# Strided tiles of rows in a sparse graph attention kernel: 303 chunks of edges for 321

### Which function is being tuned?

```python
# x: (8192, 128) f32, adj: (8192, 8192) int32; P(adj[i, j] = 1) = 4 * w[i] * w[j] / 8192, w ~ (1 + i) ** -0.5, mean 1
for l in range(4):
    h = relu(layernorm(x))
    hw = h @ W[l]                                   # 128 x 128; layer 3 has four heads of 32
    e = leaky_relu((hw @ a_src)[:, None] + (hw @ a_dst)[None, :])
    att = softmax(where(adj > 0, e, -9e15), axis=1) # layer 2 drops weights under 1e-4 and scales by the degree
    y = att @ hw
    x = x + (y if l < 2 else elu(hw + y) if l == 2 else elu(y))
```

### Which lines change?

Rows 0 to 2047 stay in tiles of 128 consecutive rows. From row 2048 to 3583 tile t (16 to 27) takes every 12th row, from 3584 on tile t (28 to 63) takes every 36th. Each of the 12 tiles gets 4 chunks and each of the 36 gets 3, where before tiles 16 to 20 had 5, tiles 21 to 40 had 4 and the others 3. All transfers of rows (adjacency, x, the tables, the output) follow the new order by their access patterns, x is loaded in three transfers for one, and tiles 16 to 23 are now in units of four, so that there are 25 units for 27. The dense branch gets the same order (its edits are left out below).

```diff
@@ -37,8 +37,31 @@
 
 
 
+MIXED = [(16, 28), (28, 64)]
+
+
+def mix_of(t):
+    return next(((lo, hi) for lo, hi in MIXED if lo <= t < hi), None)
+
+
+def tile_rows(t):
+    if mix_of(t) is None:
+        return range(t * P, (t + 1) * P)
+    lo, hi = mix_of(t)
+    return range(lo * P + t - lo, hi * P, hi - lo)
+
+
+def of_tiles(rows, t, n):
+
+    if mix_of(t) is None:
+        return rows[t * P:(t + n) * P, :].rearrange("(a p) c -> p a c", p=P)
+    lo, hi = mix_of(t)
+    return rows[lo * P:hi * P, :].rearrange("(p a) c -> p a c", a=hi - lo)[:, t - lo:t - lo + n, :]
+
+
+
 def tile_chunks(t):
-    for first, chunks in ((41, 3), (21, 4), (13, 5), (9, 6), (6, 7), (5, 8), (4, 9), (3, 10), (2, 12), (1, 15)):
+    for first, chunks in ((28, 3), (16, 4), (13, 5), (9, 6), (6, 7), (5, 8), (4, 9), (3, 10), (2, 12), (1, 15)):
         if t >= first:
             return chunks
     return HUB_CHUNKS[0] + HUB_CHUNKS[1]
@@ -47,7 +70,7 @@
 
 def tile_edges(t):
     root = [(1 + i) ** -0.5 for i in range(N)]
-    mean = 0.000488281 * N * sum(root[t * P:(t + 1) * P]) * N / sum(root)
+    mean = 0.000488281 * N * sum(root[i] for i in tile_rows(t)) * N / sum(root)
     need = mean + 4.5 * mean ** 0.5 + 4
     return min(-(-int(need + 1) // 16) * 16, P * tile_chunks(t))
 
@@ -190,7 +213,7 @@
         return range(at, at + CHUNKS[self.tiles[i]])
 
 
-GROUPING = [[t] for t in range(8)] + [[t, t + 1] for t in range(8, 24, 2)] + [list(range(t, t + 4)) for t in range(24, 60, 4)] + [[60, 61], [62, 63]]
+GROUPING = [[t] for t in range(8)] + [[t, t + 1] for t in range(8, 16, 2)] + [list(range(t, t + 4)) for t in range(16, 60, 4)] + [[60, 61], [62, 63]]
 UNITS = [Unit(u, tiles) for u, tiles in enumerate(GROUPING)]
 NU = len(UNITS)
 MOST = max(unit.chunks for unit in UNITS[1:])
@@ -771,7 +794,7 @@
                         .then_inc(s_adj_loaded[m % 3], 16)
                     return
                 t = max(i - 1, 0)
-                sp.dma_start(into, adj[t * P:(t + 1) * P, half * (N // 2):(half + 1) * (N // 2)])\
+                sp.dma_start(into, of_tiles(adj, t, 1)[:, 0, half * (N // 2):(half + 1) * (N // 2)])\
                     .then_inc(s_adj_loaded[m % 3], 16)
 
             def save_block(b):
@@ -783,7 +806,7 @@
 
             def save_table(l, quad):
                 sp.wait_ge(s_h_sb, quad + l * QUADS + 1)
-                sp.dma_start(tables[l][2 + quad * 4 * P:2 + (quad + 1) * 4 * P, :].rearrange("(a p) c -> p a c", p=P),
+                sp.dma_start(of_tiles(tables[l][2:N + 2, :], quad * 4, 4),
                              hs[:, quad * 4:(quad + 1) * 4, 0:WIDE[l]]).then_inc(s_table, 16)
 
             def save_mean(l):
@@ -793,7 +816,8 @@
 
             load_half(0, 0)
             load_half(1, 0)
-            sp.dma_start(xs[:, :, :], x.rearrange("(t p) f -> p t f", p=P)).then_inc(s_x_loaded, 16)
+            for lo, hi in [(0, MIXED[0][0])] + MIXED:
+                sp.dma_start(xs[:, lo:hi, :], of_tiles(x, lo, hi - lo)).then_inc(s_x_loaded, 16)
             load_half(1, 1)
             sp.wait_ge(s_fixed, 1)
             for l in range(LAYERS):
@@ -831,8 +855,7 @@
             def save_x(unit):
                 sp.wait_ge(*x_ready(3, unit.u))
                 t0, n = unit.tiles[0], len(unit.tiles)
-                sp.dma_start(out[t0 * P:(t0 + n) * P, :].rearrange("(a p) c -> p a c", p=P),
-                             xs[:, t0:t0 + n, :]).then_inc(s_out, 16)
+                sp.dma_start(of_tiles(out, t0, n), xs[:, t0:t0 + n, :]).then_inc(s_out, 16)
 
             sp.wait_ge(s_fixed_rows, 16 * LAYERS)
             sp.wait_ge(s_flag, 1)
...
@@ -1629,7 +1663,7 @@
                         node_add(dve, 0, i // 4 - 1)
                         node_split(dve, 0, i // 4 - 1)
                     if i // 4 < QUADS:
-                        node_stats(dve, 0, i // 4, (s_x_loaded, 16))
+                        node_stats(dve, 0, i // 4, (s_x_loaded, 16 * (1 + len(MIXED))))
             mean_begin(dve, 0)
             mean_keep(dve, 0, 0)
...
```

More of the change, by code:

```diff
@@ L865, in _, with dense_rows, rows_of_tile @@
                 for l in range(LAYERS):
-                    def dense_rows(t):
+                    def dense_rows(t, mix):
+                        def rows_of_tile(a):
+                            if mix is None:
+                                return a[bass.ds(t * P, P), :]
+                            lo, hi = mix
+                            return a[lo * P:hi * P, :].rearrange("(p a) c -> p a c", a=hi - lo)[:, bass.ds(t - lo, 1), :]
                         n = t + l * TILES
@@ L872, in dense_rows @@
                         sp.nop(nofuse=True)
-                        sp.dma_start(adj_row[:, :], adj[bass.ds(t * P, P), :]).then_inc(s_adj_tile, 16)
+                        sp.dma_start(adj_row[:, :] if mix is None else adj_row[:, :].unsqueeze(1), rows_of_tile(adj)).then_inc(s_adj_tile, 16)
                         if l == 3:
@@ L876, in dense_rows @@
                             sp.nop(nofuse=True)
-                            sp.dma_start(out[bass.ds(t * P, P), :], xs[:, t, :]).then_inc(s_out, 16)
-                    over_tiles(sp, dense_rows)
+                            sp.dma_start(rows_of_tile(out), xs[:, t, :] if mix is None else xs[:, bass.ds(t, 1), :]).then_inc(s_out, 16)
+                    dense_rows(0, None)
+                    with sp.Fori(1, MIXED[0][0]) as t:
+                        dense_rows(t, None)
+                    for lo, hi in MIXED:
+                        with sp.Fori(lo, hi) as t:
+                            dense_rows(t, (lo, hi))
                 sp.wait_ge(s_out, 16 * TILES)
@@ L1886, in front @@
                         dve.wait_ge(s_dscore, n - 1)
-                    nc.vector.tensor_scalar(m, adj_row[:, g * 512:(g + 1) * 512], 0.0, -UNIT, ALU.is_le, ALU.mult)\
+                    group_cols = adj_row[:, g * 512:(g + 1) * 512]
+                    if mix_of(g * BANK):
+                        lo, hi = mix_of(g * BANK)
+                        group_cols = adj_row[:, lo * P:hi * P].rearrange("p (j a) -> p a j", a=hi - lo)[:, g * BANK - lo:g * BANK - lo + BANK, :]
+                        m = m.rearrange("p (a j) -> p a j", j=P)
+                    nc.vector.tensor_scalar(m, group_cols, 0.0, -UNIT, ALU.is_le, ALU.mult)\
                         .then_inc(s_adj_tile_mask, 1)
@@ L1891, in front @@
                     dve.nop(nofuse=True)
-                    nc.vector.tensor_tensor_reduce(out=scores[:, g * 512:(g + 1) * 512], in0=D[par][:, :], in1=m,
+                    nc.vector.tensor_tensor_reduce(out=scores[:, g * 512:(g + 1) * 512], in0=D[par][:, :], in1=mask[:, par * 512:par * 512 + 512],
                                                    scale=1.0, scalar=FLOOR, op0=ALU.add, op1=ALU.max,
```

### What does the profiler show before the change?

How to read it: one execution, slowest core, us unless ns; L and a number is a source line. 1 busy time by engine, 2 the same in 40 slices (tenths; PEclk the granted TensorE clock), 3 DMA queues, 4 the chain that set the end, 5 groups by cost and what they waited for, 6 DMA issues and landing times.

```text
span 2604.5 us, 58121 instructions
## 1 busy us (share of the span) xinstructions
PE 1392.4 (53%) x22696; PEld 1281.2 (49%) x22696; DVE 1693.5 (65%) x5375; ACT 979.7 (38%) x2108; POOL 1641.8 (63%) x2085
## 2 busy tenths in 40 slices
PE   0266544444444264556435556635786884556355
PEld 0265544444443164446435545625676773545355
DVE  6979999999998253545424445633775774676456
ACT  5568788888886111212201112211222231122122
POOL 1166565554545677777377777647777744777774
PEclk9999999999999975666655656655555556677566
DMA  8579999999996344444334444524444442445443
GB/s 299 222 298 381 368 393 397 399 405 391 410 393 251 107 117 122 116 107 118 110 78 128 103 114 113 130 72 106 106 123 111 118 116 70 106 115 139 112 123 86
DMA packets 166118, 493.12 MB, mean 189 GB/s; under 512 B 32056, under 2 KB 102288, under 8 KB 148432
## 3 DMA queue, kind: packets, MB, share of 16 engines
q1 hardware_dynamic: 120192, 400.90, 41.8%
q0 software_dynamic: 45648, 88.46, 15.8%
HBM read 445.69 MB, written 43.55 MB: 188 GB/s over the span
## 4 chain that ended last, share of the span: by engine, by line
POOL 45%; issue 18%; DVE 11%; DMA 10%; PE 9%; ACT 6%; SPq 1%; DVEq 0%; ACTq 0%; POOLq 0%
POOL arena L995 42%; DVE arena L1601 5%; DMA arena<-in_adj 5%; ACT arena L1305 4%; DMA owner_dram<-arena 3%; PE AG L1040 3%; PE AG L1177 2%; PE PT L1040 1%; POOL arena L941 1%; POOL arena L961 1%; DMA arena<-table,columns 1%; DVE arena L1836 1%; PE HN L644 1%; DVE stats L592 1%; PE ZT L644 1%
## 5 line engine op out<-in xcount | busy, mean ns | idle before, releaser
L995 POOL DMA_INDIRECT arena<-table,columns x1284 | 1215.0, 946 | 519.9 <-issue 396.4
L1601 DVE FIND_INDEX8 arena<-ones,arena 128x8 uint32<-128x136 bf16 (+15 forms) x592 | 635.4, 1080 | 0.0
L1177 PE MATMUL AG<-arena 128*128 128x129 f32 (+2 forms) x2568 | 549.7, 387 | 96.9 <-DVE arena L1836 95.9
L1177 PEld LDWEIGHTS AG<-arena 128*128 128x128 f32 x2568 | 491.7, 287 | 107.2 <-DVE arena L1836 106.7
L1305 ACT ACTIVATE arena<-arena 128x896 bf16<-128x896 int32 (+17 forms) x656 | 511.6, 861 | 55.3 <-DMA arena<-in_adj 44.6
L1699 DVE TENSOR_TENSOR arena<-PT,arena 128x768 bf16<-128x768 f32 (+8 forms) x78 | 72.5, 929 | 344.3 <-DMA arena<-table,columns 344.3
L961 POOL TENSOR_SCALAR arena<-iota_row,arena 128x128 bf16<-128x128 f32 x321 | 187.5, 601 | 171.6 <-DMA owner_dram<-arena 165.8
L1119 PE MATMUL D<-slot_mask,ident_b 128*128 128x16 bf16 (+3 forms) x252 | 48.4, 192 | 420.4 <-issue 404.8
L1383 ACT ACTIVATE arena<-arena 128x1536 f32<-128x1536 bf16 (+9 forms) x116 | 160.1, 1384 | 229.4 <-PE AG L1177 229.4
L1119 PEld LDWEIGHTS D<-slot_mask,ident_b 128*128 128x128 bf16 x252 | 27.3, 108 | 434.3 <-issue 434.2
L1040 PE MATMUL AG<-arena 128*128 128x3 bf16 x5808 | 167.7, 167 | 76.6 <-issue 41.6
(11 more groups left out here) (176 smaller groups left out, 2257.4 us busy)
## 6 DMA issues: line engine op xcount, KB each, us to landing
arena<-in_adj SPq DMA_DIRECT2D x128, 2048.0 KB, 11.3
arena<-table,columns POOLq DMA_INDIRECT x1284, 2.6
table<-hs SPq DMA_DIRECT2D x48, 270.0 KB
arena<-turned_dram SPq DMA_DIRECT2D x24, 384.0 KB
arena<-owner_dram SPq DMA_DIRECT2D x24, 384.0 KB
arena<-turned_dram SPq DMA_DIRECT2D x16, 512.0 KB
arena<-owner_dram SPq DMA_DIRECT2D x16, 512.0 KB
arena<-turned_dram SPq DMA_DIRECT2D x16, 320.0 KB
```

The lines of the kernel that those rows point to most:

```text
L995: pool.indirect_dma_start(out=rows[0:n, c, :], out_offset=None, in_=tables[l], in_offset=bass.IndirectOffsetOnAxis(ap=columns[0:n, unit.ch ...
L1177: op = nc.tensor.matmul(AG[:, 256 * (t % 4):256 * (t % 4) + wide], turned32[n % 2][:, (c - first) * P:(c - first + 1) * P], rows[:, c, 0:w ...
L1601: op = nc.vector.max_index(where[:, i % 2, r, :], ones[:, 0:8], flags[i % 2][:, places[r]:places[r] + bounds[r + 1] - bounds[r] + 8])
```

### How fast was the old version?

| what | value |
|---|---|
| time, median of 3 | 2600.12 us (2599.92 to 2603.57) |
| the profiled execution, its own time | 2606.21 us |
| its span, first to last instruction | 2604.5 us |
| busy share PE / DVE / ACT / POOL | 53% / 65% / 38% / 63% |
| mean granted TensorE clock | 0.754 of full |
| first and last gather start | 852.7 us, 2579.7 us |
| chain that ended last, by engine | POOL 45%, issue 18%, DVE 11%, DMA 10%, PE 9%, ACT 6% |

### Did it help?

The kernel now needs 3.6% less time.

The changed kernel takes 2509.38 us (median of 4, 2505.07 to 2510.27) against 2601.85 us (median of 4) for the kernel before: a ratio of 0.9644, 95% interval 0.963 to 0.9658, or 92.5 us less. The profiled execution took 2508.72 us with a span of 2505.5 us.

What follows compares the result with a forecast made beforehand. The prediction took GpSimd's indirect gathers to bound the four layers, with DMA and VectorE busy in list building. 89 us from gathers plus 5 from the building stage made 94: 2600 - 94 = 2506 us, range 2492 to 2522.

Steps and rivals of the forecast that it cites:

- the term for the gathers: Four layers: 72 gathers fewer, 18 chunks per layer, at 1.25 us each; 89 us after the short ones.
- the term for the building stage: First 853 us, building the lists: 5 us gained, about 3 from less to save, perhaps 2 from x.
- A gather costs 1.25 us on the path: Four layers, GpSimd: 0.946 us per gather plus 0.305 us between two; VectorE and TensorE wait for gathers.
- 72 gathers less are 89 us: Four layers: 90 us at 1.25 us each, less about 1 us for layer 0's short gathers, 0.87 against 0.95.
- The three waits for the next layer's table: Layer ends: 122.9 us in three stretches hangs on the last, unchanged units and stays.
- The tail behind the last gather: End of the kernel: hangs on the last, unchanged units and stays.
- room in the ring: GpSimd's gathers: no new ring wait, as 16-chunk units exist already and the ring holds 70 chunks or more.
- The building stage gains 5 us: First 853 us: VectorE's searches stay; about 3 us from less to save, perhaps 2 from longer x pieces.
- The 2 us for x: First 60 us: x in 6 and 18 KB pieces instead of 512 B for three quarters, perhaps 2 us.
- The term of the 18 chunks: Building stage: 18 x 64 KB less to save, 1.2 MB, about 3 us if DMA ends the waits.
- Rows 384 KB or 1.1 MB apart could read more slowly: Adjacency loads: a fifth slower on 48 of 64 tiles adds about 120 us, giving 2626 us; slower 0.03.

### Why the prediction came out right, and where its terms were off

The forecast was 2506 us with a range of 2492 to 2522; measured were 2509.4 us, 92.5 us less than before where the forecast had 94. The main cause is the number of indirect gathers, 1212 for 1284. GpSimd issues one per chunk, back to back, every 1.25 us, and the other engines' work in a layer waits for them. The kernel before, with 72 gathers left out and all other work of its 321 chunks kept, ran at 0.9668 of its time (2518.6 us); the whole change ran at 0.9644 (2509.4 us); the new order of rows with the old 321 chunks ran at 0.9988 (2599.2 us). That the sum came so close is partly luck: the term for the gathers was 5 us too high, and the term for the building stage, the first 853 us, about as much too low.

Two lines from the page of the kernel before, VectorE's longest wait and the gathers' way from issue to landing:

```profile
L1699 DVE TENSOR_TENSOR arena<-PT,arena 128x768 bf16<-128x768 f32 (+8 forms) x78 | 72.5, 929 | 344.3 <-DMA arena<-table,columns 344.3
...
arena<-table,columns POOLq DMA_INDIRECT x1284, 2.6
```

- *A gather costs 1.25 us on the path, and VectorE and TensorE wait for it*: right. VectorE stood 344.3 us before this one operation, for gathered rows. With 72 gathers left out but TensorE's and VectorE's work kept, the stretches of gathers lost 86.5 us, 1.20 us for each (the 18 left out per layer were all short ones). That a gather is paid nearly by the instruction, not by the row, shows within the profile before: one of 32 rows takes 0.87 us and one of 128 rows 0.95. The Trainium skill, on its page "Perfetto Trace Analysis", section "DMA Instruction — SWDGE (GPSIMD)", says that the recorded time of such an instruction ends when its descriptors are generated and not when the data has moved; the trace agrees, with 0.95 us for the instruction and 2.6 us from issue to landing.
- *72 gathers less are 89 us, as only some in layer 0 are short ones*: too high by 5 us. Short gathers are in every layer, not in layer 0 alone: 35 or 36 of the 321 in each layer fetched fewer than 128 rows, at a mean of 1.215 us from start to start against 1.2555. The equal tiles fill their chunks, so per layer 32 short gathers went and 14 full ones came: 32 x 1.215 - 14 x 1.2555 = 21.3 us, 85 us for four layers. Measured were 84.0, with the full ones 1.0 ns slower from start to start in the changed kernel's profile.
- *The three waits for the next layer's table and the tail behind the last gather stay, and GpSimd gets no new wait for room in the ring*: right for the waits (124.3 for 122.9 us) and the ring (0.9 for 0.6 us). The tail behind the last gather was 18.8 us for 23.9 in the two profiles, but 20.0 to 20.4 us in the four other kernels, among them two with the units of before and 321 chunks. So it looks like spread of single executions, and part of why the profiled spans differ by 99.0 us and the medians by 92.5.
- *The building stage gains 5 us: 3 by less to save, 2 by longer pieces of x*: too low, the first gather started 11.3 us earlier in the profiles. The 2 us for x are not shown: the half tile behind x came 3.3 us earlier, but at the last search 1.2 us was left, within the 1.6 us by which two kernels with the same building stage differed (825.1 and 826.7 us), and with x in short pieces again the kernel was as fast (2508.9 us). The term of the 18 chunks was too small: with the new order and 321 chunks the last search ended at 833.7 us, with 303 chunks at 825.1 to 826.7, so the chunks give 7 to 9 us where I had 3 by their 1.2 MB of stores. My step counted only bytes. Each chunk also costs list matmuls, comparisons on GpSimd and a transpose in a chain from engine to engine (TensorE ran 9481 matmuls for 9803 between 60 and 850 us); which of them ends the waits wasn't tested, and stays open.
- *Rows 384 KB or 1.1 MB apart could read more slowly* (the strongest way to a slower kernel): it did not happen. The 2 MB loads landed after a median of 11.1 us, after 11.3 with the new order and 321 chunks, and after 11.3 before; a load still reads 16 KB in one piece per row.
- The two units less per layer, which the forecast gave no term: worth nothing that can be measured. With 27 units the changed kernel took 2506.2 us.

### What carries over to other kernels?

When one engine issues instructions back to back at a nearly fixed price each, count the instructions, not the bytes: here a repacking that leaves the data the same and fills the chunks better was worth 1.2 us for each gather it saved. Check beforehand which of the instructions that go are the cheap, partly filled ones, as repacking removes those first. A few us won at the start of a stage whose engines are over 90% busy can shrink on the way (here 3.3 us to 1.2 or less): follow a gain to the event that ends the stage before counting it.

### What was not expected of the hardware?

TensorE's granted clock in the building stage differed between executions, and the time did not follow it. The page's rows for the new order with 321 chunks (busy tenths of TensorE, then the clock, 40 slices):

```profile
PE   0266544444444264556536546634886774556455
...
PEclk9996555555555566666656666665555566677666
```

and for the changed kernel:

```profile
PE   0266545444434244566616446644776885556555
...
PEclk9999999999999996666656657665555656676667
```

In the first, the clock falls within the building stage to 0.50, the level of 1.2 GHz, and is 0.50 from 400 to 830 us; in the second it is 1.00 there, 2.4 GHz. Up to the fourth slice, in which it falls, TensorE was busy alike in both: 0, 2, 6 and 6 tenths. With 303 chunks in 27 units the clock was 0.50 in that window too, and the kernel took 2506.2 us; one of the changed kernel's own executions took 2505.07 us at a mean clock of 0.616, another 2508.72 at 0.765. Of 13 executions of the kernel before, six at a mean clock of 0.62 to 0.63 took 2599.4 to 2605.8 us, and seven at 0.76 to 0.77 took 2601.1 to 2606.0. So TensorE's clock does not set the time of the building stage. In the layers it was 0.62 to 0.67 in all six profiles, so what it costs there is not shown. What makes the clock fall in one execution and not in another is open.

From 20 to 40 us three kernels with x in pieces of 512 B moved 350, 354 and 355 GB/s, and three with pieces of 6 and 18 KB for most of it 428, 429 and 430, at DMA shares of 1.04 to 1.05 and of 1.01. The Trainium skill, page "DMA: Bandwidth & Descriptors", section "Specifications", gives 512 B or more as the transfer size for line rate; with x at exactly that size this case's traces show the lower rate, so here the measurement decides.
